# Leaf networks over slot tiles: TensorE takes two tiles at a time instead of one

### Which function is being tuned?

```python
leaf = cur - N_NODES                      # 4 hard decisions per row
sel = one_hot(leaf, 16)
hidden_all = relu(einsum('nd,ldh->lnh', xf, w1) + b1[:, None, :])   # 512 -> 64
hidden = hidden_all * sel.T[:, :, None]
out = einsum('lnh,lho->no', hidden, w2) + sel @ b2                  # 64 -> 512
...
q, k, v = three such networks
attn = softmax(einsum('bqd,bkd->bqk', q, k) / sqrt(512))
return einsum('bqk,bkd->bqd', attn, v)
```

### Which lines change?

`walk` is rewritten for a depth of four tiles, for ScalarE and VectorE. TensorE has its own order, in pairs: transposes of tiles a and a + 1, first layers of a - 2 and a - 1, second layers of a - 4 and a - 3. `x_slotT`, `w1_leaf`, `hidden_T`, `hT` and `hT_one` have four buffers in place of two; the waits for their reuse look three tiles back and not one. The PSUM banks stay two for each purpose. ScalarE copies the transposed rows before the weights. The keys of the third tree are transposed after every second pair. GpSimd's gathers keep their order.

```diff
@@ -192,11 +192,11 @@
         set0_words = LEAVES * W1 + 2 * LEAVES * D + 3 * D + 2 * HID
         leaf_set(1)
         x_slot = [sb(f"x_slot{i}", [P, D]) for i in range(4)]
-        x_slotT = [sb(f"x_slotT{i}", [P, D]) for i in range(2)]
-        w1_leaf = [sb(f"w1_leaf{i}", [P, W1]) for i in range(2)]
-        hidden_T = [sb(f"hidden_T{i}", [HID, P]) for i in range(2)]
-        hT = [sb(f"hT{i}", [P, P], F32R) for i in range(2)]
-        hT_one = [sb(f"hT_one{i}", [P, P], F32R) for i in range(2)]
+        x_slotT = [sb(f"x_slotT{i}", [P, D]) for i in range(4)]
+        w1_leaf = [sb(f"w1_leaf{i}", [P, W1]) for i in range(4)]
+        hidden_T = [sb(f"hidden_T{i}", [HID, P]) for i in range(4)]
+        hT = [sb(f"hT{i}", [P, P], F32R) for i in range(4)]
+        hT_one = [sb(f"hT_one{i}", [P, P], F32R) for i in range(4)]
         y_slot = [sb(f"y_slot{i}", [P, D]) for i in range(4)]
         leaf_scope.close()
         scope = route_scope = ExitStack()
@@ -451,30 +451,33 @@
 
         def walk(engine, step, n0, split_leaf=None, key_tile=None):
 
-
-
+            def after(m, leaf, turn, key):
+                if split_leaf and leaf is not None:
+                    split_leaf(leaf, turn)
+                if key_tile and key is not None:
+                    key_tile(key)
 
             def turn(i):
                 for k in range(4):
-                    step(i * 4 + (k + 3), (k + 3 + n0) % 4)
-                    if split_leaf and k % 2:
-                        split_leaf(i * 2 + k // 2, i)
-                    if key_tile and k == 3:
-                        key_tile(i)
-
-            for m in range(3):
+                    m = i * 4 + (k + 4)
+                    step(m, (k + n0) % 4)
+                    after(m, i * 2 + k // 2 if k % 2 else None, i, i if k == 3 else None)
+
+            for m in range(4):
                 step(m, (m + n0) % 4)
-            turn(0)
-            with engine.Fori(1, TQ - 1) as i:
+            written_out = TURNS if WRITE_OUT and n0 == 0 else 1
+            for i in range(written_out):
                 turn(i)
-            for m in range(SLOT_TILES, SLOT_TILES + 2):
+            if written_out < TURNS:
+                with engine.Fori(written_out, TURNS) as i:
+                    turn(i)
+            for m in range(4 * TURNS + 4, SLOT_TILES + 4):
                 step(m, (m + n0) % 4)
-                if split_leaf:
-                    split_leaf(LEAVES - 2 + m - SLOT_TILES, LEAVES // 2 - 1)
-                if key_tile and m > SLOT_TILES:
-                    key_tile(TQ - 1)
-
-
+                leaf = m - 4 * TURNS - 4 + 2 * TURNS
+                after(m, leaf if leaf < LEAVES else None, leaf // 2, {SLOT_TILES: TURNS, SLOT_TILES + 3: TURNS + 1}.get(m))
+
+        TURNS = LEAVES // 2 - 2
+        WRITE_OUT = False
         W2_IN = 16
 
         def stored_in(f, q):
@@ -990,7 +993,7 @@
                     pe.wait_ge(w1_leaf_ready, j + (n0 + 1))
                     at_least(pe, hidden_ready, j + (n0 - 1))
                     for k in range(KD):
-                        last = pe.matmul(pT[q][0:HID, 0:P], w1_leaf[q][:, k * HID:(k + 1) * HID],
+                        last = pe.matmul(pT[q % 2][0:HID, 0:P], w1_leaf[q][:, k * HID:(k + 1) * HID],
                                          x_slotT[q][:, k * P:(k + 1) * P], start=k == 0, stop=k == KD - 1)
                     last.then_inc(h_filled, 1)
 
@@ -1000,35 +1003,53 @@
                     pe.wait_ge(hT_one_ready, j + (n0 + 1))
                     at_least(pe, y_ready, j + (n0 - 1))
 
-                    pe.matmul(bank(2 + q), hT[q][:, :], w2_hi[f % 2][:, ds(leaf, 1), :], start=True, stop=False)
-                    pe.matmul(bank(2 + q), hT_one[q][0:HID + 2, :], w2_lo[f % 2][0:HID + 2, ds(leaf, 1), :],
+                    pe.matmul(bank(2 + q % 2), hT[q][:, :], w2_hi[f % 2][:, ds(leaf, 1), :], start=True, stop=False)
+                    pe.matmul(bank(2 + q % 2), hT_one[q][0:HID + 2, :], w2_lo[f % 2][0:HID + 2, ds(leaf, 1), :],
                               start=False, stop=True).then_inc(y_filled, 1)
-
-                def step(m, q):
-
-                    edge = isinstance(m, int)
-                    if edge and m == SLOT_TILES and f + 1 < F:
-                        pe.wait_ge(tables_ready, F)
-                        turn_b1(f + 1)
-                    if not edge or m < SLOT_TILES:
-                        turn_rows(m, q)
-                    if not edge or 1 <= m <= SLOT_TILES:
-                        first_layer(m - 1, (q + 1) % 2)
-                    if f == 0 and edge and m in (1, 2):
-                        find_slots(m)
-                    if edge and m == 2:
-                        pe.wait_ge(w2_lo_ready, LEAVES * (f + 1))
-                        pe.wait_ge(b2_placed, 32 * (f + 1))
-                        pe.wait_ge(hT_ones, 2)
-                    if not edge or 2 <= m:
-                        second_layer(m - 2, q % 2)
 
                 def turn_keys(t):
                     if isinstance(t, int) and t == 0:
                         pe.wait_ge(b1_placed, F)
                     keys_turned(t, pE)
 
-                walk(pe, step, n0, key_tile=turn_keys if f == F - 1 else None)
+                def pair(a, first):
+
+                    def stage(lag, work):
+                        for s in range(2):
+                            if not isinstance(a, int) or 0 <= a + s - lag < SLOT_TILES:
+                                work(a + (s - lag), (first + s - lag) % 4)
+
+                    edge = isinstance(a, int)
+                    if edge and a == SLOT_TILES + 1 and f + 1 < F:
+                        pe.wait_ge(tables_ready, F)
+                        turn_b1(f + 1)
+                    stage(0, turn_rows)
+                    stage(2, first_layer)
+                    if f == 0 and edge and a in (0, 2):
+                        find_slots(a // 2 + 1)
+                    if edge and a == 4:
+                        pe.wait_ge(w2_lo_ready, LEAVES * (f + 1))
+                        pe.wait_ge(b2_placed, 32 * (f + 1))
+                        pe.wait_ge(hT_ones, 4)
+                    stage(4, second_layer)
+
+                def turn(i):
+                    pair(i * 4 + 4, n0 % 4)
+                    pair(i * 4 + 6, (n0 + 2) % 4)
+                    if f == F - 1:
+                        turn_keys(i)
+
+                pair(0, n0 % 4)
+                pair(2, (n0 + 2) % 4)
+                turn(0)
+                with pe.Fori(1, TURNS) as i:
+                    turn(i)
+                for a in range(4 * TURNS + 4, SLOT_TILES + 4, 2):
+                    pair(a, (a + n0) % 4)
+                    if f == F - 1 and a == SLOT_TILES - 1:
+                        turn_keys(TURNS)
+                if f == F - 1:
+                    turn_keys(TURNS + 1)
 
 
             def turn_query(n):
@@ -1236,29 +1257,29 @@
                 def take_w1(j, q):
 
                     leaf = act.value_load(tile_leaf[0:1, ds(j + f * HI_PAD, 1)], min_val=0, max_val=LEAVES - 1)
-                    at_least(act, h_filled, j + (n0 - 1))
-                    at_least(act, hidden_ready, j + (n0 - 1))
+                    at_least(act, h_filled, j + (n0 - 3))
+                    at_least(act, hidden_ready, j + (n0 - 3))
                     nc.scalar.copy(w1_leaf[q][:, :], w1[f % 2][:, ds(leaf, 1), :]).then_inc(w1_leaf_ready, 1)
 
                 def rows_T(j, q):
                     act.wait_ge(slot_turned, j + (n0 + 1))
-                    at_least(act, h_filled, j + (n0 - 1))
-                    nc.scalar.copy(x_slotT[q][:, :], bank(q)).then_inc(slotT_ready, 1)
+                    at_least(act, h_filled, j + (n0 - 3))
+                    nc.scalar.copy(x_slotT[q][:, :], bank(q % 2)).then_inc(slotT_ready, 1)
 
                 def hidden_one(j, q):
                     act.wait_ge(hidden_ready, j + (n0 + 1))
-                    at_least(act, y_filled, j + (n0 - 1))
+                    at_least(act, y_filled, j + (n0 - 3))
                     if isinstance(j, int) and j + n0 == 0:
-                        act.wait_ge(hT_ones, 2)
+                        act.wait_ge(hT_ones, 4)
                     nc.scalar.copy(hT_one[q][0:HID, :], hidden_T[q][:, :]).then_inc(hT_one_ready, 1)
 
                 def step(m, q):
                     edge = isinstance(m, int)
                     if not edge or m < SLOT_TILES:
-                        take_w1(m, q % 2)
-                        rows_T(m, q % 2)
-                    if not edge or 1 <= m <= SLOT_TILES:
-                        hidden_one(m - 1, (q + 1) % 2)
+                        rows_T(m, q)
+                        take_w1(m, q)
+                    if not edge or 2 <= m < SLOT_TILES + 2:
+                        hidden_one(m - 2, (q + 2) % 4)
                     if edge and m == 2 and f + 1 < F:
                         b2_high(f + 1)
 
@@ -1709,11 +1730,11 @@
 
                 def hidden(j, q):
                     dve.wait_ge(h_filled, j + (n0 + 1))
```

(18 more changed lines are left out.)

### What did one profiled run look like?

The page is one execution under the profiler, slowest core; times in us unless marked ns, Lnnn a source line. Parts: engine busy times, 40 slices in busy tenths (PEclk is TensorE's granted clock), DMA queues, the critical chain, the costliest instruction groups (busy, mean ns, idle before and its releaser), DMA issues.

```text
span 988.4 us, 17512 instructions
## 1 busy us (share of the span) xinstructions
PE 888.2 (90%) x4901; PEld 737.8 (75%) x4902; DVE 579.7 (59%) x1234; ACT 365.1 (37%) x708; POOL 261.0 (26%) x294
## 2 busy tenths in 40 slices
PE   5889999999889999999722899999999599999998
PEld 4467999999778999998612676777777478888886
DVE  3874555555775544544388788788688334443332
ACT  2443222222342222222161577677566223322221
POOL 0440111112153111111173343444554232210000
PEclk8999999999999999999855899899999799999999
DMA  6431111111351111103501685795775333322211
GB/s 246 144 101 39 59 58 58 54 54 60 119 170 43 44 42 42 42 32 117 130 13 42 195 271 181 209 278 178 218 225 180 99 101 101 105 79 66 64 59 53
DMA packets 62891, 108.10 MB, mean 109 GB/s; under 512 B 10792, under 2 KB 27326, under 8 KB 62854
## 3 DMA queue, kind: packets, MB, share of 16 engines
q1 hardware_dynamic: 51574, 82.45, 25.6%
q0 software_dynamic: 11280, 25.20, 9.5%
HBM read 82.23 MB, written 36.96 MB: 121 GB/s over the span
## 4 chain that ended last, share of the span: by engine, by line
PE 79%; DVE 9%; issue 4%; DMA 3%; ACT 2%; POOL 1%; SPq 1%; ACTq 1%; DVEq 0%; POOLq 0%
PE pT L993 8%; PE pZ L422 7%; PE pZ L423 7%; PE pZ L424 7%; PE pS L422 7%; PE pS L424 7%; PE pS L423 7%; PE pS L985 4%; PE pS L1003 3%; PE pT L788 3%; PE pS L1004 2%; PE pE L841 1%; DVE c_norm L1414 1%; PE pT L1045 1%; PE pE L422 1%
## 5 line engine op out<-in xcount | busy, mean ns | idle before, releaser
L1917 POOL DMA_INDIRECT x_slot<-norm_rows,slot_index x93 | 94.3, 1014 | 119.9 <-PE pS L985 92.1
L993 PE MATMUL pT<-x_slotT,w_leaf 128*64 128x128 f32 x744 | 105.7, 287 | 2.9 <-ACT x_slotT L1246 2.9
L993 PEld LDWEIGHTS pT<-x_slotT,w_leaf 128*64 128x64 f32 x744 | 82.5, 141 | 19.3 <-issue 13.7
L422 PE MATMUL pZ<-ctx_hi,PT_hi 128*128 128x384 f32 x256 | 90.0, 351 | 0.0
L423 PE MATMUL pZ<-ctx_lo,PT_hi 128*128 128x384 f32 x256 | 86.8, 339 | 0.0
L424 PE MATMUL pZ<-ctx_hi,PT_lo 128*128 128x384 f32 x256 | 86.7, 339 | 0.0
L422 PE MATMUL pS<-ctxT_hi,q_hi 128*128 128x512 f32 x192 | 80.1, 417 | 1.3 <-DVE q_lo L1398 1.3
L424 PE MATMUL pS<-ctxT_hi,q_lo 128*128 128x512 f32 x192 | 76.1, 396 | 0.0
L423 PE MATMUL pS<-ctxT_lo,q_hi 128*128 128x512 f32 x192 | 76.0, 396 | 0.0
L1439 DVE TENSOR_TENSOR PT_lo<-pT,PT_hi 128x512 fp32r<-128x512 f32 x64 | 44.1, 691 | 50.0 <-ACT PT_hi L1138 49.9
L1138 ACT CAST PT_hi<-pT 128x512 fp32r<-128x512 f32 x64 | 37.3, 586 | 89.3 <-PE pT L788 89.3
(11 more groups left out here) (257 smaller groups left out, 2021.0 us busy)
## 6 DMA issues: line engine op xcount, KB each, us to landing
slot_rows<-y_slot SPq DMA_DIRECT2D x93, 256.0 KB
c_raw<-in_ctx_dram SPq DMA_DIRECT2D x80, 192.0 KB, 2.7
x_raw<-in_x_dram SPq DMA_DIRECT2D x16, 256.0 KB, 2.7
x_res<-in_x_dram SPq DMA_DIRECT2D x16, 256.0 KB, 2.8
mid_rows<-x_mid SPq DMA_DIRECT2D x16, 256.0 KB, 2.0
norm_rows<-x_norm SPq DMA_DIRECT2D x16, 256.0 KB, 2.0
mid_tile<-mid_rows SPq DMA_DIRECT2D x16, 256.0 KB, 2.7
out_dram<-out_tile SPq DMA_DIRECT2D x16, 256.0 KB, 2.0
```

Of the source, the lines that this page charges most:

```text
L422: pe.matmul(dst, left[0], right[0], start=first, stop=False)
L993: last = pe.matmul(pT[q][0:HID, 0:P], w1_leaf[q][:, k * HID:(k + 1) * HID], x_slotT[q][:, k * P:(k + 1) * P], start=k == 0, stop=k == KD - 1)
L1917: g.indirect_dma_start(out=x_slot[q][:, :], out_offset=None, in_=norm_rows, in_offset=bass.IndirectOffsetOnAxis(ap=slot_index[:, j + f * H ...
```

### How long did it take before?

| | |
|---|---|
| median of three runs | 989.24 us |
| the profiled execution: time, and span | 990.41 us, 988.4 us |
| TensorE busy over the span | 888.2 us (90%) |
| VectorE, ScalarE, GpSimd busy | 579.7, 365.1, 261.0 us |
| transposes of slot tiles, first and last start | 537.3 and 761.7 us |
| in 575 to 600 us: TensorE, VectorE, ScalarE busy | 24.09, 20.93, 18.73 us |
| in 615 to 618 and 618 to 621 us (first change of tree): TensorE busy | 1.62 and 1.58 us |
| first layer (L993): matmuls, busy | 744, 105.7 us |
| copies of the result (L1725): count, mean | 93, 692 ns |

### Did it help?

The edit cost 3.2% of the run time.

The changed kernel takes 1019.47 us (median of 4 runs, 1015.39 to 1022.25) against 988.70 us for the kernel before in the same comparison: 1.0322 times as long, 95% interval 1.0281 to 1.0363. It is slower by about 31 us.

The account below looks back on a forecast made before the run. The prediction saw no late wait at the steady pace, with VectorE capping any gain: no change there. Adding +11 us in the third tree and -3 us at changes of tree gave +8 us: 997 us, range 984 to 1009.

Parts of the forecast that it names:

- Third tree: Third tree's key groups: slot rows gathered too late for pairs, TensorE waits 3.0 us, 12.1 us instead of 9.87; +11 us.
- Changes of tree: At the two changes of tree, TensorE idle about 3 us each; 1.5 us each may return, -3 us, an estimate.
- weight splits one step earlier: At changes of tree: splits ending a step earlier, with four transposes ahead of the first product, may return 1.5 us each.
- Steady pace: Two leaf stages without keys: one slot tile every 2.13 us, no late wait for buffers to shorten; no change.
- pauses of issue: Weight loads pause 0.17 us ahead of each first layer; as many pauses per pair as two tiles have now.
- VectorE capped the pace: Leaf stages without keys: VectorE is busy 20.9 of 25 us, so it would cap a gain anyway.
- The way to the other side: Pauses tied to stage changes, halved by pairing (16 us over 93 tiles), key wait partly hidden; near 980 us; faster 0.23.

### Why was the prediction right on the side and wrong on the size?

The forecast was slower, 997 us within 984 to 1009; measured were 1019.47 us. The main cause is the one that it named, at about twice its size: in the third tree GpSimd's order of gathers no longer fits TensorE's order in pairs. With the key and value gathers moved one slot tile later, and nothing else, the changed kernel took 997.84 us, 21.6 us less.

- **Third tree, forecast as a wait of 3.0 us for slot rows in each of five groups, 11 us in all.** A group is four tiles with one transpose of keys. The mechanism held: GpSimd gathers the next slot tile only behind a key gather that waits for the keys just turned and a value gather that waits for the values just split, and TensorE waited 2.25 to 3.54 us in five groups (and 0.93 us once). The step that failed is the size of this term: it cost 21.6 us. The sum put at nothing what the clock costs behind a wait: at a granted clock of 0.57 to 0.62 the sixteen weight loads of two first layers took 2.93 to 3.27 us behind the five waits and not 1.72, 6.7 us together. And it went by one group of 9.87 us, where the five took 9.47 us on average before; with the change they took 13.75 us and not 12.1. Over the third tree waits for slot rows rose from 0.7 to 16.5 us and weight loads from 54.9 to 63.3 us.
- **Changes of tree, forecast as 3 us of gain in all.** From the transpose of the next tree's biases to its first slot transpose the kernel before takes 3.9 us, the changed one 10.2: a cost of 12.5 us over the two. The step that failed is the reading that weight splits one step earlier help. The load of these weights is issued behind the store of a result whose copy the deeper pipeline makes two steps later, and ScalarE waits 2.9 us for it at each change; with the load issued four stores earlier, each change takes 7.1 to 7.2 us. What makes the remaining 3.2 us each is not shown by a run of its own. The trace has the last second layers waiting 1.60 and 1.82 us for VectorE to empty two PSUM banks, and one second layer more in this stretch than before, some 0.6 us by an estimate from the 0.58 us between two of them.
- **Steady pace, forecast as no change because the pauses of issue would stay as many.** The reason was wrong, and the result held within a few us. The second first layer of a pair follows the first without a pause (sixteen weight loads in 1.72 us), and over the kernel the idle time ahead of the first layers' loads fell from 19.3 to 9.7 us. In the second tree it fell from 6.6 to 2.9 us, but rose from 7.4 to 9.5 us ahead of the second layers' loads and from 2.0 to 4.2 us ahead of those of the slot transposes. The second tree takes 68.7 to 70.1 us in four kernels with pairs, and 70.8 and 67.8 in two without: no gain that can be told from their spread. The first takes 72.6 to 74.6 us with pairs, and 75.7 and 76.2 without, of which some 0.6 us is the second layer that now comes after the biases. That VectorE capped the pace, as the forecast also had it, no run tested.
- **The way to the other side, pauses halved and a time near 980 us.** Ahead of the first layers the pauses did halve; in the second tree as much idle time came back elsewhere.

With the gathers moved and the weight loads issued earlier the kernel with pairs takes 991.97 us, 1.0049 times the kernel before (1.0021 to 1.0078). In the kernel before the gathers moved alone give 0.9969 (0.9941 to 0.9997), so their order costs the 21.6 us only together with the pairs. The gain in the first tree was not followed up, and how VectorE's order could empty the last results sooner was not tried.

### What carries over to other kernels?

When one engine's order is made coarser, look at every queue that was laid out against the old order, the gathers and the loads first: here rows whose gather had to wait for a transpose of keys were used four tiles after it before, and one pair and one tile after it with the change, and moving the gathers by one place gave 21.6 us back. A deeper pipeline delays every load or store that is tied to its last stage; if the consumer of such a load does not move with it, it waits, as ScalarE did for 2.9 us at each change of tree. When a forecast adds a wait of some microseconds to TensorE, add what the clock costs behind it, as a trace of that kernel shows it; here it was 1.2 to 1.6 us on the loads behind each wait of 2.25 to 3.54 us.

### What did the runs show of the hardware?

Behind each of five waits of 2.25 to 3.54 us in the third tree the granted clock was 0.57 to 0.62 on the mean of the next 4 us, and the same sixteen weight loads took 2.93 to 3.27 us and not 1.72. In the changed kernel with the gathers moved, loads of 2.90 us stood behind a wait of 1.90 us; behind one of 0.93 us they took 1.72. Over the third tree the mean was 0.88 with six waits for slot rows (16.5 us) and 0.94 with two (2.7 us). It was 0.98 in the kernel before, and 0.95 there with the gathers moved and no such wait, so the mean alone does not tell how many there were. The pause of 0.17 us ahead of each first layer goes away where two first layers follow each other without a wait, although each still has its own waits in the program.

A gather of slot rows took 1.0 us on GpSimd and from issue to landing 2.1 to 6.7 us, 4.0 in the median, in the changed kernel.
